# A query contraction in 64x64 parts of the matmul array, with two result banks

## The diff under test

`latent_query` used three matmuls of the full array, 512 columns each, per chunk. In tiles 0 and 1 the rows are now ordered by head (64 rows of one head, then 64 of the other), so that each is contracted by matmuls of 64 rows x 64 columns: one for each head and each half (batch) of the tokens, 256 columns each. Tile 2 keeps both heads mixed and takes four matmuls of 128 rows x 64 columns. Head j is summed in bank j of a pair, and the half of the tokens chooses the rows of the array's output. The first bank is the former `LU`; the second is one of the two `LQ` banks, so that the next tile into it waits until `query_lo` has read it, and `latent_query` waits until VectorE has read the tile that was in it. `query_hi` and `query_lo` work on four pieces of 64x256 instead of two of 64x512. `product_A` writes its result in two matmuls per head (128 and 64 columns) instead of one of 192, and the tables are ordered to suit.

```diff
@@ constants / lay_out
+    halves = pair_dims[:, :, :, 0:4].reshape(2, R2, HP2, 2, 2, 2, NQ).swapaxes(4, 5).reshape(P, HP2, 2 * P)
+    pair_dims = np.concatenate([halves, pair_dims[:, :, :, 4:].reshape(P, HP2, P)], axis=2)
...
-    i_a = np.concatenate([np.arange(o, o + NQ) for o in (0, 0, NQ, NQ)])
+    i_a = np.concatenate([np.arange(o, o + NQ) for o in (0, NQ, 0, NQ)])
...
-        LU = bank[2]
+        def query_banks(n):
+            return bank[2], bank[n % 2 if n else 6]
...
             def query_lo(n):
-                for j in range(2):
-                    at, to = slice(XC * j, XC * j + XC), slice(XC - XC * j, 2 * XC - XC * j)
-                    v.wait_ge(lu_hi, 2 * n + j + 1)
-                    nc.vector.tensor_tensor(l_u[to, n % 2, j, :], LU[at, :], l_u[at, n % 2, j, :].bitcast(F32),
-                                            ALU.subtract).then_inc(lu_ok, 1)
+                for half in range(2):
+                    at, to = slice(XC * half, XC * half + XC), slice(XC - XC * half, 2 * XC - XC * half)
+                    cols = slice(S * half, S * half + S)
+                    for j in range(2):
+                        v.wait_ge(lu_hi, 4 * n + 2 * half + j + 1)
+                        nc.vector.tensor_tensor(l_u[to, n % 2, j, cols], query_banks(n)[j][at, 0:S],
+                                                l_u[at, n % 2, j, cols].bitcast(F32), ALU.subtract).then_inc(lu_ok, 1)
...
             def query_hi(n):
                 act.wait_ge(lu_mm, n + 1)
-                for j in range(2):
-                    at = slice(XC * j, XC * j + XC)
-                    nc.scalar.copy(l_u[at, n % 2, j, :], LU[at, :]).then_inc(lu_hi, 1)
+                for half in range(2):
+                    at = slice(XC * half, XC * half + XC)
+                    for j in range(2):
+                        nc.scalar.copy(l_u[at, n % 2, j, S * half:S * half + S], query_banks(n)[j][at, 0:S]).then_inc(lu_hi, 1)
...
             def product_A(dst, p, k):
                 for j in range(2):
-                    ins = mm(dst[:, 0:2 * Q2].rearrange("p (m j c) -> p m j c", m=BLOCKS, j=2)[:, :, j, :],
+                    mm(dst[:, 0:2 * P].rearrange("p (o j c) -> p o j c", o=2, j=2)[:, :, j, :],
+                       wq[:, 2 * p + j, k * P:k * P + P],
+                       wkc[:, 2 * p + j, 0:P].rearrange("p (o c) -> p o c", o=2), start=True, stop=True)
+                    ins = mm(dst[:, 2 * P:3 * P].rearrange("p (m j c) -> p m j c", m=2, j=2)[:, :, j, :],
                              wq[:, 2 * p + j, k * P:k * P + P],
-                             wkc[:, 2 * p + j, :].rearrange("p (m c) -> p m c", m=BLOCKS), start=True, stop=True)
+                             wkc[:, 2 * p + j, P:Q2].rearrange("p (m c) -> p m c", m=2), start=True, stop=True)
...
             def latent_tile(n, o):
+                if o == 0 and n > 2:
+                    pe.wait_ge(lu_ok, 4 * (n - 1))
...
             def latent_query(n):
                 pe.wait_ge(lb_add, n + 1)
                 if n:
-                    pe.wait_ge(lu_ok, 2 * n)
-                for o in range(TILES):
-                    ins = mm(LU[:, :], Gw[:, chunk(n)[0], o, :], l_rot[:, o, :], start=(o == 0), stop=(o == TILES - 1))
+                    pe.wait_ge(lu_ok, 4 * n)
+                    pe.wait_ge(lb_rot, min(TILES * n + 5, TILES * CHUNKS))
+                p, dst = chunk(n)[0], query_banks(n)
+                for o in range(2):
+                    for j, half in ((0, 0), (1, 1), (0, 1), (1, 0)):
+                        rows, cols = slice(XC * j, XC * j + XC), slice(XC * half, XC * half + XC)
+                        mm(dst[j][cols, 0:S], Gw[rows, p, o, rows], l_rot[rows, o, S * half:S * half + S], start=(o == 0), stop=False)
+                for j in range(2):
+                    for half in range(2):
+                        cols = slice(XC * half, XC * half + XC)
+                        ins = mm(dst[j][cols, 0:S], Gw[:, p, 2, XC * j:XC * j + XC], l_rot[:, 2, S * half:S * half + S],
+                                 start=False, stop=True)
                 ins.then_inc(lu_mm, 1)
...
             def step_scores(s):
-                pe.wait_ge(lu_ok, 2 * n + 2)
+                pe.wait_ge(lu_ok, 2 * s + 2)
```

More of the change, by code:

```diff
@@ L165, in lay_out @@
         "wkc": g["L1_xattn_w_kc_q"][:, :, pairs].transpose(1, 0, 2),
-        "qr_T": pair_dims.reshape(P, HP2, 2 * Q2),
+        "qr_T": pair_dims,
         "kr_T": pair_keys.reshape(P, HP2, P),
@@ L2508, in _ @@
                 if s in (STEPS - 3, STEPS - 2):
+                    pe.wait_ge(lu_ok, 4 * CHUNKS)
                     for t in {STEPS - 3: (0, 1), STEPS - 2: (2, 3)}[s]:
@@ L2511, in _ @@
                 if s == STEPS - 1:
-                    pe.wait_ge(lu_ok, 2 * CHUNKS)
+                    pe.wait_ge(lu_ok, 4 * CHUNKS)
                     ln_turn(5, 0, LNB[0])
```

## The program it belongs to

```python
def _L1_xattn_ref(hidden_q, kv_c, Wq, w_kc_q, w_kc_kv, W_qr, W_kr, Wo):
    # H = 16 heads, K = 128, D_C = 64, D_CQ = 192, R = 64
    q_hk = (hidden_q @ Wq.T).reshape(Bv, Sv, H, K)
    q_big = jnp.einsum('bshk,hkq->bshq', q_hk, w_kc_q)
    q_big = _apply_rope(q_big, sin_q[None, :, None, :], cos_q[None, :, None, :])
    kv_r = _apply_rope(kv_c, sin_k[None], cos_k[None])
    q_r = jnp.einsum('bshq,hqr->bhsr', q_big, W_qr)
    k_r = jnp.einsum('bld,hdr->bhlr', kv_r, W_kr)
    scores = jnp.einsum('bhsr,bhlr->bhsl', q_r, k_r)
    attn = jax.nn.softmax(scores, axis=-1)
    ctx_c = jnp.einsum('bhsl,bld->bhsd', attn, kv_r)
    ctx_lat = jnp.einsum('bhsd,hkd->bhsk', ctx_c, w_kc_kv)
    return ctx_lat.transpose(0, 2, 1, 3).reshape(Bv, Sv, H * K) @ Wo.T
...
x = x + _L1_xattn_ref(_layernorm(x, axis=-1), ctx_512, ...)
```

## The kernel as it stood

| | |
|---|---|
| time, median of 3 runs | 918.42 us (918.01 to 919.23) |
| the profiled execution | 918.67 us, span 916.9 us |
| TensorE matmul busy | 877.0 us, 96% of the span |
| VectorE busy | 605.3 us, 66% |
| ScalarE busy | 480.2 us, 52% |
| GpSimd busy | 356.1 us, 39% |
| chain that ended last | TensorE 79%, VectorE 9%, ScalarE 6% |
| granted TensorE clock | 0.995 |

### Profiler output for the unedited kernel

The page is one execution under the profiler, slowest core; times in us unless marked ns, Lnnn a source line. Parts: engine busy times, 40 slices in busy tenths (PEclk is TensorE's granted clock), DMA queues, the critical chain, the costliest instruction groups (busy, mean ns, idle before and its releaser), DMA issues.

```text
span 916.9 us, 16767 instructions
## 1 busy us (share of the span) xinstructions
PE 877.0 (96%) x5636; PEld 742.6 (81%) x5636; DVE 605.3 (66%) x1622; ACT 480.2 (52%) x1568; POOL 356.1 (39%) x304
## 2 busy tenths in 40 slices
PE   4999999999999999999899999899999999999997
PEld 4889999999999888787666666577777767789997
DVE  6577677776775375543467777666677653478887
ACT  3655665656653012243787783466666574443332
POOL 2233333343331010002465585667776663711000
PEclk9999999999999999999999999999999999999999
DMA  4112111120134100610000000000100110000000
GB/s 135 33 32 65 31 43 51 31 63 31 33 138 145 70 1 25 274 35 1 1 1 2 1 2 1 1 0 2 67 27 5 43 47 1 1 1 13 12 11 12
DMA packets 12278, 34.12 MB, mean 37 GB/s; under 512 B 2680, under 2 KB 7800, under 8 KB 11200
## 3 DMA queue, kind: packets, MB, share of 16 engines
q1 hardware_dynamic: 12224, 33.42, 10.7%
HBM read 32.36 MB, written 1.05 MB: 36 GB/s over the span
## 4 chain that ended last, share of the span: by engine, by line
PE 79%; DVE 9%; ACT 6%; issue 3%; POOL 3%; DMA 0%; SPq 0%; DVEq 0%; POOLq 0%
PE bank L1934 14%; PE bank L2356 6%; PE bank L2464 6%; PE bank L2044 5%; PE bank L1946 4%; PE bank L2392 4%; PE bank L2424 3%; PE bank L1982 3%; PE bank L2546 3%; PE bank L1970 3%; PE bank L2416 3%; PE bank L1957 3%; PE bank L2405 3%; ACT work L1723 2%; PE bank L2448 2%
## 5 line engine op out<-in xcount | busy, mean ns | idle before, releaser
L711 POOL TENSOR_TENSOR norm<-norm,half 128x8 f32<-128x8 f32 x32 | 52.6, 1644 | 142.3 <-DVE norm L931 142.3
L1934 PE MATMUL bank<-W_hi,H_hi 128*128 128x384 f32 x256 | 94.0, 367 | 0.7 <-DVE H_lo L915 0.7
L807 POOL TENSOR_TENSOR work<-work,l_rc 128x512 f32<-128x512 f32 x64 | 65.4, 1045 | 68.3 <-DVE l_rc L1288 68.3
L1934 PE MATMUL bank<-W_lo,H_hi 128*128 128x384 f32 x256 | 86.9, 340 | 0.0
L1934 PE MATMUL bank<-W_hi,H_lo 128*128 128x384 f32 x256 | 86.7, 339 | 0.0
L1769 ACT ACTIVATE work<-bank,l_nm 128x256 f32<-128x256 f32 x128 | 59.0, 473 | 49.6 <-DVE l_nm L1282 49.2
L763 POOL TENSOR_TENSOR work<-work,a_rc 128x512 f32<-128x512 f32 x64 | 65.3, 1042 | 40.7 <-DVE a_rc L1221 40.5
L1282 DVE TENSOR_REDUCE l_nm<-bank 128x2 f32<-128x512 f32 x64 | 41.2, 686 | 39.7 <-PE bank L2405 39.7
L1519 ACT COPY work<-bank 128x512 f32<-128x512 f32 x64 | 37.7, 589 | 55.2 <-PE bank L1957 55.2
L688 POOL TENSOR_TENSOR ln_r<-ln_var,half 128x2 f32<-128x2 f32 x24 | 16.8, 699 | 127.7 <-DVE ln_var L882 127.5
L1723 ACT ACTIVATE work<-bank,a_nm 128x256 f32<-128x256 f32 x128 | 60.4, 506 | 6.9 <-DVE a_nm L1217 6.6
(11 more groups left out here) (276 smaller groups left out, 2627.1 us busy)
## 6 DMA issues: line engine op xcount, KB each, us to landing
HN<-in_w_head SPq DMA_DIRECT2D x14, 512.0 KB, 3.3
work<-in_qkv_b SPq DMA_DIRECT2D x16, 192.0 KB, 3.9
o_w<-in_o_w SPq DMA_DIRECT2D x1, 2048.0 KB, 10.5
big<-in_wq SPq DMA_DIRECT2D x1, 2048.0 KB, 11.6
o_w<-in_wo_T SPq DMA_DIRECT2D x1, 2048.0 KB, 16.6
big<-in_e_gu SPq DMA_DIRECT2D x1, 2048.0 KB, 7.4
work<-in_wkc SPq DMA_DIRECT2D x1, 1536.0 KB, 7.6
big<-in_qr_T SPq DMA_DIRECT2D x1, 1536.0 KB, 6.3
```

Of the source, the lines that this page charges most:

```text
L711: nc.gpsimd.tensor_tensor(norm[:, 1, a, :], norm[:, 0, a, :], half[:, 0:NT], ALU.pow).then_inc(ss_pow, 1)
L807: nc.gpsimd.tensor_tensor(l_p[:, n], l_p[:, n], l_rc[:, n, :].unsqueeze(2).broadcast_to([P, TB, S]), ALU.mult).then_inc(lp_ok, 1)
L1934: ins = mm(PJ[t % 3][:, 0:3 * D0], x_part[:, k, cols], w_part[:, j, k, 0:3 * D0], start=(k == 0 and m == 0), stop=(k == KT - 1 and m == 2))
```

## Forecast, written ahead of the run

TensorE was taken to bound the changed stage; -12 us (contraction) + 5 (bank wait) + 1.5 (product for A) = -5.5 us, so 912.9 us, range 907.0 to 918.5.

## Timing with the edit

Run time went up by 0.71%.

The change made the kernel slower: 924.82 us (median of 4 runs, 924.25 to 927.04) against 918.83 us, a ratio of 1.0071 with a 95% interval of 1.0056 to 1.0086. The forecast was 912.9 us.

What follows compares the result with a forecast made beforehand.

Steps and rivals of the forecast that it cites:

- the product for A in two matmuls per head: Before the latent stage: 64 records become 128 shorter ones, 0.02 to 0.03 us per added one, costing 1.5 us.
- the saving in the contraction: Query contraction of the latent stage: array quarters overlap, saving 0.75 us per chunk, 12 us over 16 chunks.
- Its rival: Query contraction: quarters overlap only two at a time, nothing gained, about 925 us; slower was given 0.12.
- The wait for the second bank: Next chunk's first latent tile waits for the last residual subtraction: 0.35 us per chunk, 5 us in all.

## Review

### Why the prediction was wrong

The forecast was 912.9 us, a gain; the kernel took 924.8 us against 918.8.

**The main cause of the outcome is the product for A in two matmuls per head, far ahead of the changed stage.** (A is the product of two weights that is made before the latent stage, 32 matmuls of 192 columns in the kernel before.) Put alone into the kernel before, the split made it 5.8 us slower (924.3 against 918.5 us); with the product in one piece again the changed kernel took 920.4 instead of 924.8 us, 4.5 us less. The prediction gave it 1.5 us, 0.02 to 0.03 us for each of 64 added records, and named no row for that price. In the traces of the two kernels the stretch of these products grew by 4.3 us. This term of the sum is the step that failed with the largest part in the measured loss; a second one, the saving in the contraction, is further off in microseconds and follows below.

The rows say why. A product of 192 columns starts a record every 0.163 us. That is the time of its columns at 2.4 GHz, taken twice (2 x 192 / 2.4 = 160 ns), and a record of 512 columns in the old contraction fits the same sum (427 ns against 0.43 us). After the split, the timeline of the changed kernel shows (L2133 is the piece of 128 columns, L2136 that of 64):

```profile
415.05 0.38 PE L2133 MATMUL bank<-work,big 128*128 128x128 f32 x2
...
415.27 0.33 PE L2136 MATMUL bank<-work,big 128*128 128x64 f32 x2
...
415.38 0.30 PEld L2133 LDWEIGHTS bank<-work,big 128*128 128x128 f32 x2
415.44 0.44 PE L2133 MATMUL bank<-work,big 128*128 128x128 f32 x2
...
415.61 0.30 PEld L2136 LDWEIGHTS bank<-work,big 128*128 128x128 f32 x2
415.72 0.33 PE L2136 MATMUL bank<-work,big 128*128 128x64 f32 x2
...
415.83 0.30 PEld L2133 LDWEIGHTS bank<-work,big 128*128 128x128 f32 x2
```

The columns are the same, but a head takes 415.72 - 415.27 = 0.45 us instead of 2 x 0.163 = 0.326. Its four weight loads start evenly, two every 0.22 us, so 0.112 us apart, and set the pace: the 64 columns of a record would take 2 x 64 / 2.4 = 53 ns, less than the load of the next 128 columns of weights. The kernel before held a row that shows this price, a product of only 8 columns whose records also load 128 columns of weights:

```profile
407.50 1.08 PEld L2081 LDWEIGHTS bank<-f_w,work 128*128 128x128 f32 x8
...
407.72 0.95 PE L2081 MATMUL bank<-f_w,work 128*128 128x8 f32 x8
```

By the starts in the trace these records, after the first, follow each other at 0.112 us too. It is not a fixed price of a record, since the records of 64x64 parts below start every 0.047 us. No run changed the loads alone. By the Trainium skill, "TensorE: Matmul & The Clock Gate", section "LDWEIGHTS (loading the stationary operand)", a load takes about its number of columns divided by 1.2 GHz, 107 ns for 128, whatever rows it has; the trace agrees, with 0.112 us from one load to the next.

By this spacing the split costs 32 heads x 0.12 = 3.9 us. Of the 4.3 us measured, about 1.6 are put down to the clock (next paragraph), which leaves 2.7 for the loads. The difference of 1.2 us is time that the kernel before lost in this stretch and the kernel after did not. 0.6 us of it is this wait of TensorE for VectorE's layer norm in the kernel before, which the longer products cover; the rest was not traced further.

```profile
PE bank L1888 <- DVE HN L896: 0.6, 1, 0.6
```

The clock adds to this. The granted clock of 401 to 434 us was 0.95, against 1.00 before: about 3 us at 1.2 GHz. In that time one pair of records took 0.74 us where it had taken 0.44:

```profile
421.25 0.74 PE L2133 MATMUL bank<-work,big 128*128 128x128 f32 x2
```

All three profiled executions with the split had the lower level in this stretch, for 3, 3 and 10 us, and none of the three without it. At 0.47 us lost for each of these microseconds (3.2 us for 6.8, between two of the kernels with the split), the clock is about 1.6 of the 4.3 us; this is an estimate. Over all runs, the mean granted clock was 0.987 to 0.993 with the split and 0.991 to 0.995 without. Whether the split itself brings the clock down is not shown: in two of the three executions the first fall came only 0.7 us after the first of these products, behind other work, and a fall of 3 us also stood in the self-attention of one kernel with the split and of one without. No run tried it by itself.

**The saving in the contraction was right in kind and too large; in microseconds it is the largest miss.** (A chunk is one of the 16 rounds of the latent stage, one contraction each.) The prediction said that quarters of the array overlap as parts of 32 rows and 32 columns do. They do: 16 records of 64x64 parts start within 0.71 us, 0.047 us each, and by their starts they come four at a time, within 0.02 us. Its rival, that only two overlap and the kernel takes about 925 us, is out; that the time came to 925 us all the same is chance. But of the 0.75 us expected per chunk the distance from the start of the contraction to the second score matmul fell by only 0.44 us (2.70 to 2.26), 7 us over 16 chunks instead of 12. The missing 0.3 us lie where the shape changes: up to the first 128x64 record it is 1.02 us for an expected 0.96, from there to the first record of the full array 1.02 for 0.88, and 0.1 us more passes before the next. The weights of the 128x64 parts are loaded 0.39 us after the last load of the 64x64 ones, and again 0.39 us pass before the first load of a full array. By the Trainium skill, "TensorEngine Tiling (Array Packing)", section "Tiling Modes", changing the mode drains the array; the two gaps are in keeping with that, but no run changed the order or number of the shapes.

**The wait for the second bank was right in the chunk and missed at the start of the stage.** The first latent tile of a chunk writes a bank that VectorE's residual subtraction must have read. 0.35 us per chunk were forecast and 0.36 measured. With 0.07 us more between the tile and the contraction (6.54 to 6.61 us) this takes back the whole 0.44 us, which is why 12.45 us stayed 12.44. Not foreseen was one wait of 2.1 us in the first odd step, where nothing covers the subtraction; with the product for A in one piece it was most of what was left in the latent stage, 1.9 us. With the subtractions ahead of the row maxima the chunk fell to 12.10 us, so the wait hid 0.34 of the 0.44 us saved.

Summed up by stretch, the kernel after lost 4.3 us in the products for A and 2.7 us in the latent stage (2.1 us of it the one wait, the rest mostly a longer stretch at the lower clock right at the stage's start, 7 us against 3), and saved nothing in the steady chunks; 1.5 us less ahead of and behind all this brings it to the 5.5 us between the two profiled executions. Against the forecast, 11.5 us lie between -5.5 and the measured +6.0: 5 us are the saving, 2.8 the product for A, 2.1 the one wait, about 1 the longer way from tile to contraction. No one of them alone makes the loss. With the product for A in one piece and the subtractions moved the kernel took 915.2 us, 0.36% less than before. That kernel leaves out the new order of A's columns, so the 3.3 us are what the parts of the array and the moved subtractions are worth together; how to get that order without the second matmul was not tried.

### What to carry to other kernels

Before splitting a matmul for the sake of its layout, compare the columns of each piece with the time of one weight load: a piece shorter than the load costs a whole load, and it counts even far from the stage in question if TensorE is the bound there. A result bank borrowed from another user is only as free as its last reader; put the read that frees it ahead of work that isn't urgent, and look at the first and last rounds of a loop by themselves, since the work that hides a wait may be missing there. Count each change of array shape as a gap of its own.

### What the runs showed of the hardware

- Float32 matmul records of 128 and 64 columns in turn, each behind a load of 128 columns of weights, cost 0.112 us each on average; those of 8 columns cost as much. By its columns at 2.4 GHz the record of 64 takes 0.053 us (an estimate from the 0.163 us of 192 columns).
- Float32 matmuls in 64x64 parts, ordered (0,0), (1,1), (0,1), (1,0) over row and column halves with one bank for each row half, overlapped four at a time: 0.047 us per record of 256 columns.
- Going from 64x64 to 128x64 parts and then to the full array left 0.39 us between weight loads each time.
- In the changed kernel the granted clock fell to 1.2 GHz for 3 us, 20 us into the products for A, with TensorE busy for all of the 401 to 434 us; in another kernel with the split it was low for 10 us of that stretch.
